# Attention products in 64x32 tiles of TensorE, scores from half-precision parts

## What was changed

Keys, queries, shifts and masks are held, stored and loaded as float16 parts in place of 32-bit ones. Each score block is computed by four 64x32 tiles of TensorE in place of one 64x128 tile, and each output product by two 64x32 tiles, one per half of the keys, in place of one 128x32 tile; the halves go to two banks, which VectorE adds. The score ring has two pairs of banks, the outputs have two pairs. TensorE's order within a tile becomes scores, outputs of the tile before, scores, side piece, with smaller side pieces at other places (`plan`, `side`). VectorE's work within a unit is reordered. The scale of the queries goes from 64 to 4, and a fourth condition is added to the flag of the safe path.

```diff
-CUTS_OF = [0] + [7] * (NQ - 1) + [5] * (UNITS - NQ - 1) + [4]
+CUTS_OF = [0, 7, 8, 8] + [5, 2, 6, 7] * (NC - 2) + [5, 2, 6, 4]
-S_RING = 3
+S_RING = 2
+BANKS = 8
-WAVE_AT = (2, 3, 5, 6, 8, 9)
+SIDES_AT = [((6, 7, 9, 10), (2, 3, 5, 6, 8, 9), (2, 4, 6, 8), (2, 4, 6)),
+            ((2, 4, 6, 7, 9, 10), (2, 4, 5, 7, 9, 10), (2, 4, 6, 8, 10, 11), (2, 4, 5, 7, 8, 10))]
...
-        kst = sb("kst", [P, H // 2, KV + 1], F32)
+        kst = sb("kst", [P, H // 2, KV + 1], F32)[:].bitcast(F16)
-        qparts = sb("qparts", [P, DH, PARTS, CH], F32R)
+        qraw = sb("qparts", [P, DH, PARTS, CH], F32)
+        qparts = qraw[:].bitcast(F16)[:, :, :, 0:CH]
-        amat = nc.alloc_sbuf_tensor_at(f"amat_{layer}", [P, DH, P], F32R, offset=scratch_base)
+        amat = nc.alloc_sbuf_tensor_at(f"amat_{layer}", [P, DH, P], F16, offset=scratch_base)
-        kparts = nc.alloc_sbuf_tensor_at(f"kparts_{layer}", [P, DH, PARTS, KV + 1], F32R, offset=late_base)
+        kparts = nc.alloc_sbuf_tensor_at(f"kparts_{layer}", [P, DH, PARTS, KV + 1], F16, offset=late_base)
...
-        outp = [banks[:, 2 * S_RING + i, :] for i in range(2)]
+        outp = [banks[:, 2 * S_RING + 2 * i:2 * S_RING + 2 * i + 2, :] for i in range(2)]
...
@@ finish(u)
-                nc.vector.tensor_copy(osum, outp[u % 2]).then_inc(out_read, 1)
+                nc.vector.tensor_copy(osum, outp[u % 2][:, 0, :]).then_inc(half_read, 1)
+                dve.wait_ge(half_read, u + 1)
+                nc.vector.tensor_tensor(osum, osum, outp[u % 2][:, 1, :], ALU.add).then_inc(out_read, 1)
...
@@ scores(G)
-                for a in range(2):
-                    stack = slice(HALF * a, HALF * a + STACK)
-                    last = nc.tensor.matmul(score[G % S_RING][0:m, a, :], kst[stack, 2 * q + n % 2, t * P:t * P + m].bitcast(F32R),
-                                            qst[stack, u % Q_RING, n % 2, :].bitcast(F32R), start=True, stop=True,
-                                            tile_position=(HALF * a, 0))
+                for j in range(0, m, GROUP):
+                    wide = min(GROUP, m - j)
+                    for a in range(2):
+                        stack = slice(HALF * a, HALF * a + STACK)
+                        last = nc.tensor.matmul(score[G % S_RING][j:j + wide, a, :], kst[stack, 2 * q + n % 2, t * P + j:t * P + j + wide],
+                                                qst[stack, u % Q_RING, n % 2, :], start=True, stop=True,
+                                                tile_position=(HALF * a, j))
@@ outputs(u, t)
-                for j in range(QH):
-                    last = nc.tensor.matmul(outp[u % 2][GROUP * j:GROUP * (j + 1), :], v[0:m, t, u % NQ, j, :],
-                                            prob[0:m, (u * KT + t) % P_RING, j, :], start=(t == 0), stop=(t == KT - 1),
-                                            tile_position=(0, GROUP * j))
+                for a in range(2):
+                    rows = slice(HALF * a, HALF * (a + 1))
+                    for j in range(QH):
+                        last = nc.tensor.matmul(outp[u % 2][GROUP * j:GROUP * (j + 1), a, :], v[rows, t, u % NQ, j, :],
+                                                prob[rows, (u * KT + t) % P_RING, j, :], start=(t == 0), stop=(t == KT - 1),
+                                                tile_position=(HALF * a, GROUP * j))
@@ the loop over units and tiles
-                    for G in (2 * (u * KT + t) + S_RING, 2 * (u * KT + t) + S_RING + 1):
-                        if G < UNITS * PAIRS:
-                            scores(G)
-                    outputs(u, t)
+                    G = 2 * (u * KT + t) + S_RING
+                    if G < UNITS * PAIRS:
+                        scores(G)
+                    if u or t:
+                        outputs((u * KT + t - 1) // KT, (t - 1) % KT)
+                    if G + 1 < UNITS * PAIRS:
+                        scores(G + 1)
+                    if t in pieces:
+                        side(*pieces[t])
+            outputs(UNITS - 1, KT - 1)
```

More of the change, by code:

```diff
@@ L51 @@
 WSCALE = 64.0
+QSCALE = 4.0
+FAR = 65504.0
+MASKED = 4e9 / FAR
 SAFE_SCORE = 68.0
@@ L210, in attention @@
         score = [banks[:, 2 * i:2 * i + 2, :] for i in range(S_RING)]
-        outp = [banks[:, 2 * S_RING + i, :] for i in range(2)]
+        outp = [banks[:, 2 * S_RING + 2 * i:2 * S_RING + 2 * i + 2, :] for i in range(2)]
+        project = [banks[:, BANKS - 2 + i, :] for i in range(2)]
         turn = [score[0][:, 0, :], score[0][:, 1, :]]
-        pj = [score[1][:, 0, :], score[1][:, 1, :], score[2][:, 0, :]]
-        nrm = score[2][:, 1, :]
+        pj = [banks[:, 2 + i, :] for i in range(3)]
+        nrm = banks[:, 5, :]
         slow_score = [banks[:, 4 * i:4 * i + 4, :].rearrange("p b s -> p (b s)") for i in range(2)]
@@ L243, in attention @@
         on_ready, evac_step = sem("on_ready"), sem("evac_step")
-        wq_high, wq_split, bias_ready, turn_high, m_high = (
-            sem(n) for n in ("wq_high", "wq_split", "bias_ready", "turn_high", "m_high"))
+        wq_high, wq_split, turn_high, m_high = (
+            sem(n) for n in ("wq_high", "wq_split", "turn_high", "m_high"))
         if first:
@@ L300, in side_bank @@
             u = unit_of(name, c, i)
-            return outp[(u + 1) % 2] if u < UNITS else tailbank[at[name, c, i] % len(tailbank)]
+            return outp[(u + 1) % 2][:, at[name, c, i] % 2, :] if u < UNITS else tailbank[at[name, c, i] % len(tailbank)]
         def packed(c, i):
@@ L593, in clear_values @@
                     nc.gpsimd.memset(beside(b), 1.0).then_inc(v_cleared, 1)
+                pool.wait_ge(v_cleared, 2)
+                nc.gpsimd.memset(v[HALF:P, KT - 1], 0.0).then_inc(v_cleared, 1)
+                for b in range(2):
+                    pool.wait_ge(v_cleared, 3 + b)
+                    nc.gpsimd.memset(beside(b)[HALF:KLAST, KT - 1:KT], 1.0).then_inc(v_cleared, 1)
+                pool.wait_ge(v_cleared, 5)
             def load_projection():
@@ L837, in _ @@
                     nc.scalar.activation(prob[0:m, t % P_RING, 2 * (n % 2):2 * (n % 2) + 2, :],
-                                         score[G % S_RING][0:m, :, :], ACT.Exp, scale=0.25 / WSCALE).then_inc(exp_done, 1)
+                                         score[G % S_RING][0:m, :, :], ACT.Exp, scale=0.25).then_inc(exp_done, 1)
             if first:
@@ L951, in _ @@
                     nc.vector.memset(beside(b), 1.0).then_inc(v_cleared, 1)
+                dve.wait_ge(v_cleared, 2)
+                nc.vector.memset(v[HALF:P, KT - 1], 0.0).then_inc(v_cleared, 1)
+                dve.wait_ge(v_cleared, 3)
+                for b in range(2):
+                    nc.vector.memset(beside(b)[HALF:KLAST, KT - 1:KT], 1.0).then_inc(v_cleared, 1)
             if first:
@@ L1163, in out_normalise @@
                                             ALU.subtract, ALU.mult).then_inc(on_ready, 1)
-                if first and c < NC - 1:
-                    add_norm(c)
             def add_norm(c):
@@ L1242, in _ @@
                     cuts(u, 0, 1)
+                    if ahead and u:
+                        normalise(c + 1)
+                    cuts(u, 1, 4)
                     if done:
                         add_projection(c - 1, 0)
-                    if ahead and u:
-                        normalise(c + 1)
-                    cuts(u, 1, CUTS)
+                    cuts(u, 4, CUTS)
                 if first and q == 1:
+                    cuts(u, 0, 1)
                     if done:
@@ L1284, in _ @@
                         claim_late()
+                    if done and ahead:
+                        untangle(c + 1, 0)
+                        untangle(c + 1, 1)
+                    if done and c + 2 < NC:
+                        query_statistics(c + 2)
                     if done:
-                        if ahead:
-                            untangle(c + 1, 0)
-                            untangle(c + 1, 1)
                         add_projection(c - 1, 0)
@@ L1304, in _ @@
                         split_query(c + 1, 1)
+                    if not done:
+                        query_statistics(c + 2)
+                        normalise(c + 2)
                     if done:
@@ L1308, in _ @@
                         take_wave(c - 1, 0)
-                    if c + 2 < NC:
+                    if done and c + 2 < NC:
                         normalise(c + 2)
@@ L1585, in begin, with project_out @@
                 return side_bank(name, c, i)
-            def project_out(c, i, n):
-                if n == 0:
+            def project_out(c, i, n, k):
+                if n == 0 and k == 0:
                     begin("out", c, i)
@@ L1594, in project_out @@
                 tokens = slice((2 * i + n) * P, (2 * i + n + 1) * P)
-                for k in range(DH):
-                    last = nc.tensor.matmul(bank[:, n * D:(n + 1) * D], packed(c, k)[:, tokens], wo[:, k, :], start=(k == 0), stop=(k == DH - 1))
-                if n:
```

(72 more changed lines are left out.)

124 lines of the change are left out of this document (60 added, 64 removed).

## The computation

```python
def attention_ref(xq, ctx, mask, wq, bq, wk, bk, wv, bv, wo, bo):   # both layers
    q, k, v = xq @ wq + bq, ctx @ wk + bk, ctx @ wv + bv
    q, k, v = split_heads(q), split_heads(k), split_heads(v)          # 16 heads of 16
    score = einsum('bhqd,bhkd->bhqk', q, k) / sqrt(16) + masked(mask)
    alpha = softmax(score, axis=-1)
    return einsum('bhqk,bhkd->bhqd', alpha, v).merge_heads() @ wo + bo

x = x + attention_ref(layernorm(x), ctx, mask0, ...)    # layer 0
x = x + moe_ref(layernorm(x), ...)                      # 2 shared experts, 2 of 8 routed
x = x + attention_ref(layernorm(x), ctx, mask1, ...)    # layer 1
x = x + sqrt((xn @ cos(theta + noise))**2 + (xn @ sin(phi + noise))**2)   # xn = layernorm(x)
```

## Where the time went without the edit

| | |
|---|---|
| time, median of 3 | 1334.84 us |
| profiled execution | 1336.68 us, span 1334.6 us |
| PE (TensorE) busy | 1284.8 us, 96% |
| ACT (ScalarE) busy | 1036.2 us, 78% |
| DVE (VectorE) busy | 739.6 us, 55% |
| mean granted TensorE clock | 0.979 |
| ACT busy, 100 to 400 us (layer 0 attention) | 289.06 of 300 us |
| ACT busy, 970 to 1270 us (layer 1 attention) | 284.18 of 300 us |

### Its profile

One profiled execution on the slowest core, in us unless ns is written; L12 is line 12 of the kernel. 1 busy time (PEld: TensorE's weight loads), 2 busy tenths in 40 slices (PEclk: granted clock), 3 DMA queues, 4 the chain that ended last, 5 costly groups with the idle time before them and its releaser, 6 DMA issues. The chain is left out here.

```text
span 1334.6 us, 27239 instructions
## 1 busy us (share of the span) xinstructions
PE 1284.8 (96%) x9750; PEld 611.6 (46%) x9750; DVE 739.6 (55%) x1622; ACT 1036.2 (78%) x1482; POOL 179.6 (13%) x220
## 2 busy tenths in 40 slices
PE   7999999999999999998999999889999999999995
PEld 5422233332332457667999999542223223323322
DVE  5246577577467586446666666635433544433346
ACT  3699999999999853542666666359899999999993
POOL 4111120020020110332000000244210000000000
PEclk9999999999999999999999999879899999999997
DMA  8567744534537151312343343544210110110001
GB/s 219 136 200 235 235 127 152 179 101 152 183 96 241 68 180 35 107 52 92 81 144 111 114 135 107 127 129 117 72 55 1 52 33 1 36 48 1 1 1 63
DMA packets 105888, 140.78 MB, mean 105 GB/s; under 512 B 24915, under 2 KB 77522, under 8 KB 105790
## 3 DMA queue, kind: packets, MB, share of 16 engines
q1 hardware_dynamic: 88368, 102.13, 25.4%
q0 software_dynamic: 9888, 29.76, 7.0%
q10 hardware_dynamic: 7534, 7.57, 1.9%
HBM read 77.11 MB, written 51.69 MB: 97 GB/s over the span
## 5 line engine op out<-in xcount | busy, mean ns | idle before, releaser
L837 ACT ACTIVATE prob<-banks 128x1024 f32<-128x1024 f32 (+1 forms) x832 | 769.6, 1072 | 40.5 <-PE banks L1555 37.8
L1569 PE MATMUL banks<-prob,v 128*32 128x512 f32 (+1 forms) x3328 | 447.1, 609 | 3.0 <-issue 1.9
L1555 PE MATMUL banks<-zone,kst 52*128 52x512 f32 (+1 forms) x1664 | 337.1, 469 | 4.1 <-ACT prob L837 2.4
L1555 PEld LDWEIGHTS banks<-zone,kst 52*128 52x128 f32 (+1 forms) x1664 | 138.3, 181 | 347.2 <-ACT prob L837 308.7
L2169 PE MATMUL banks<-xsT_d,w 128*128 128x128 f16 x1776 | 124.9, 220 | 3.2 <-issue 2.9
L1569 PEld LDWEIGHTS banks<-prob,v 128*32 128x32 f32 (+1 forms) x3328 | 65.6, 108 | 131.5 <-issue 108.6
L2169 PEld LDWEIGHTS banks<-xsT_d,w 128*128 128x128 f16 x1776 | 109.8, 99 | 12.5 <-issue 8.9
L2180 PE MATMUL banks<-w,hh 128*128 128x256 f16 x592 | 107.3, 273 | 0.0
L1079 DVE RECIPROCAL late<-late 128x512 f32<-128x512 f32 x31 | 104.0, 3353 | 1.1
L1976 DVE TENSOR_TENSOR hl<-hid,hh 128x128 f16<-128x128 f32 x296 | 83.3, 291 | 32.8 <-ACT hh L1907 25.2
L1903 ACT ACTIVATE hid<-banks,b 128x128 f32<-128x128 f32 x222 | 74.6, 369 | 26.0 <-PE banks L2169 22.1
(11 more groups left out here) (270 smaller groups left out, 1284.7 us busy)
## 6 DMA issues: line engine op xcount, KB each, us to landing
weight_parts<-late SPq DMA_DIRECT2D x54, 256.0 KB, 3.2
w<-weight_parts POOLq DMA_DIRECT2D x24, 512.0 KB, 3.8
zone<-q_parts SPq DMA_DIRECT2D x180, 64.0 KB
late<-in_L_ffn_W_r SPq DMA_DIRECT2D x43, 256.0 KB, 4.0
kst<-kparts SPq DMA_DIRECT2D x88, 100.1 KB
q_parts<-qparts SPq DMA_DIRECT2D x16, 512.0 KB, 3.9
weight_parts<-more SPq DMA_DIRECT2D x26, 256.0 KB, 3.3
slot_rows<-late POOLq DMA_DIRECT2D x14, 384.0 KB, 4.1
```

Of the source, the lines that this page charges most:

```text
L837: nc.scalar.activation(prob[0:m, t % P_RING, 2 * (n % 2):2 * (n % 2) + 2, :], score[G % S_RING][0:m, :, :], ACT.Exp, scale=0.25 / WSCALE). ...
L1555: last = nc.tensor.matmul(score[G % S_RING][0:m, a, :], kst[stack, 2 * q + n % 2, t * P:t * P + m].bitcast(F32R), qst[stack, u % Q_RING, n ...
L1569: last = nc.tensor.matmul(outp[u % 2][GROUP * j:GROUP * (j + 1), :], v[0:m, t, u % NQ, j, :], prob[0:m, (u * KT + t) % P_RING, j, :], star ...
```

## Timing with the edit

Change in run time: -0.49%.

The changed kernel took 1329.5 us (median of 7 runs, 1324.22 to 1331.15), beside 1333.79 us for the kernel before in the same comparison. The ratio is 0.9951, with a 95% interval of 0.9934 to 0.9967: faster by 0.49%. The forecast was 1311 us.

A forecast was written before the change was run, and what follows sets the result against it. The prediction took ScalarE's exponentials to bound the attention loops. 1334.8 us minus 24 (loops), minus 2 (ahead of them), plus 1 (end) gave about 1310; it predicted 1311 us, 8 times in 10 between 1291 and 1338.

The forecast's parts named there:

- ScalarE bounds the loops, and only its 37.8 us of waits for scores can be won: Both attention loops: ScalarE's exponentials are the bound; only its idle time, 13.4 and 24.4 us, can be won.
- TensorE's weight loads wait 0.84 us per tile for ScalarE: Attention loops: loads for the next scores sit 0.84 us idle per tile until ScalarE frees a score bank.
- TensorE's work per tile falls from 1.9 to 1.5 us: Attention loops: half-precision score pairs take 0.25 instead of 0.45 us, outputs stay near 1.0 us, leaving room for side pieces.
- Two score buffers are enough, and a side piece eats the margin: Score ring, three buffers to two: second scores end 1.65 us after an exponential, inside 1.85 us; side pieces eat that margin.
- 14 of the 37.8 us stay, so 24 us are won: Both attention loops: about 14 us of ScalarE's 37.8 us idle time is kept, giving minus 24 us.
- The sum: Whole kernel: 1334.8 - 24 - 2 + 1, about 1310 us.
- Minus 2 us ahead of the loops, plus 1 us at the end: Smaller key parts and cheaper bound products save 2 us, a guess; VectorE's second output pass costs 1 us in the last unit.
- The way to the slower side, eight tiles that do not run abreast: Attention loops: outputs take 1.3 us, each of 416 key tiles overshoots by 0.1 us, about 1376 us; chance of slower 0.18.

## Looking back

### Why the direction was right and the size wrong

The measured outcome, 0.49% faster, is the difference of two causes. Layer 1's attention loop won 20.2 us (412.1 to 391.9 us), because both attention products have one tile shape: TensorE needs 1.30 us a key tile where it needed 1.65 us, and with both old shapes put back that loop took 413.4 us. Layer 0's loop lost 10.9 us (396.3 to 407.2 us), because of VectorE's new number of weight cuts per unit and the later side pieces it waits for. With the old numbers of cuts alone put back the kernel took 1318.8 us, and with the side pieces of the first chunk at their old places as well 1314.3 us, beside 1329.5 us as changed and 1333.8 us before.

Point by point:

- **ScalarE bounds the loops, and only its 37.8 us of waits for scores can be won.** Right in layer 1, where the waits went from 24.4 to 1.2 us. Of the 20.2 us there, about 4.4 us can be had by VectorE's order alone: the kernel before with only layer 1's chunk-2 statistics moved behind the evacuation of the queries had a loop of 407.7 us.
- **TensorE's weight loads wait 0.84 us per tile for ScalarE.** Wrong. The same 0.84 us stands in rows whose releaser is "issue", and in all three kernels with an old shape. It fits the time in which outputs of another tile shape run before the next product's weights can be loaded; with one shape those loads start 0.18 us ahead of their product, beside the running outputs. A wait whose length never changes, whatever is named as the releaser, points at the engine itself.
- **TensorE's work per tile falls from 1.9 to 1.5 us, because half precision takes a pair of scores from 0.45 to 0.25 us; the outputs stay near 1.0 us whatever their tiles.** The fall of 0.4 us was near the 0.35 us measured, but for the wrong reason, which is luck. 0.45 and 1.9 us were added from busy times that overlap; from start to start it was 0.33 us a pair and 1.65 us a tile. Half precision with the old shapes gave 1.54 us a tile, some 0.12 us less than before, and with the new schedule and two score buffers 1357.4 us, slower than before. The rest of the saving is in one shape for both products. With one product in the old shape, whichever of the two, the outputs held TensorE 0.99 to 1.02 us in place of 0.86 us, the scores 0.32 to 0.35 us in place of 0.22 us, and the kernel took 1367 us. The Trainium skill, "TensorEngine Tiling (Array Packing)", section "Key Properties", says that a change of the tiling mode drains TensorE, while different tiles of one mode work in parallel. This trace agrees: a start behind a product of another shape came 0.10 to 0.16 us later than behind one of the same.
- **Two score buffers are enough, and a side piece eats the margin.** Right as built: 1.2 us of waits in layer 1. The margin comes from the shapes: with the old ones the loop took 413.4 us. With each score product made twice the loop of layer 1 took 446.7 us, 2.15 us a tile, so two buffers forgive little once TensorE is near ScalarE's pace.
- **14 of the 37.8 us stay, so 24 us are won.** This is the step that failed: the loops gave 9.3 us in place of 24. Layer 1 alone gave 20.2 us, but layer 0 kept not a part of its 13.4 us of waits but 23.4 us. The sum has no term for VectorE's new numbers of cuts and for the later places of the side pieces that it waits for; both stood at nothing, without a reason. VectorE was busy 55% of the time, but it works in order: eight cuts in a unit in place of seven, a wait of 3.9 us for query pieces placed at tiles 6 and 8 in place of 2 and 3, and then waits of 8.4 and 3.9 us for weight loads, in place of one of 7.0 us, made it read a unit's output at 168.5 us in place of 154.0 us. Those weight loads stood in the DMA queue behind the loads of queries, which the later pieces had delayed. The output projection of that unit stands at a fixed place among TensorE's scores, so TensorE stood 9.8 us and ScalarE 10.4 us. With numbers and places undone layer 0's loop took 393.2 us, and the time was 20 us under before. That is close to the 24 us of the sum, but not by its parts: in the profiled executions layer 0's loop gave 3.2 us and layer 1's 21.3 us.
- **Minus 2 us ahead of the loops, plus 1 us at the end.** The first did not come: the stretches ahead of the first loop and between the loops together moved by +0.3 us. The tail grew by 1.8 us, but it was 1.5 us shorter in the run with the old numbers of cuts, which does not touch it, so its size is uncertain by about that.
- **The way to the slower side, eight tiles that do not run abreast.** It did not happen: the outputs in sixteen instructions held TensorE 0.86 us from their start to that of the next scores, where eight had held it 0.99 us.

What stays open:

- Why one small shape alone is some 10 us slower than none (1367 us against 1357 us). From the start of a tile's first scores through the outputs to its second scores took 1.34 us with one old shape and 1.32 us with two; over the 208 tiles of a loop that is an estimated 4 us a layer, if every tile waits for it. The loops were 5.3 and 5.6 us longer in layer 0, 1.9 and 5.6 us in layer 1.
- What half precision is worth in time. No run has three score buffers with it, or 32-bit scores in the small tiles, and the share of the third buffer was not separated from that of the new order.
- The 3.82 us wait that is left in layer 0 without the new numbers and places. In that trace VectorE waited 6.85 us for a weight load, then read a side piece until 179.5 us, and TensorE's outputs went on at 179.6 us: the same kind of delay, read from the trace and tested by no run.

### What to carry to other kernels

When two products alternate on TensorE, try them in the same tile shape, even if it doubles the instructions; here one of them alone in it was slower than none. Before moving work on an engine that is half idle, follow what it hands on in order: a late read of one output can stop the bounding engine, if a product that needs it has a fixed place in TensorE's stream. Compare a named wait with the same wait elsewhere before believing who ends it.

### What the runs showed of the hardware that I had not expected

- 32-bit score operands were nearly as fast as half-precision ones: from the start of two pairs to the outputs it took 0.66 us, and 0.54 us in half precision with the same tiles.
- The granted clock fell in the 9.8 us in which TensorE stood. The windows of the kernel after, by engine as busy us and count, then the granted clock, DMA share and GB/s:

```profile
160.00:172.00 12.00, 5.00 (x112) 1.35 (x104) 6.97 (x13) 7.18 (x8) 0.00 (x0) 0.95 0.84 288
172.00:184.00 12.00, 8.15 (x101) 2.62 (x102) 11.55 (x22) 4.69 (x5) 3.70 (x2) 0.63 0.20 61
184.00:196.00 12.00, 10.77 (x210) 3.56 (x217) 8.08 (x14) 11.94 (x14) 0.00 (x0) 1.00 0.72 223
```

  A mean of 0.63 is a stretch partly at the 1.2 GHz level. Cut finer:

```profile
168.00:170.00 2.00, 0.00 (x0) 0.00 (x0) 1.91 (x6) 0.00 (x0) 0.00 (x0) 1.00 0.66 199
...
172.00:174.00 2.00, 0.00 (x0) 0.00 (x0) 2.00 (x1) 0.00 (x0) 0.00 (x0) 0.50 0.44 157
...
178.00:180.00 2.00, 2.00 (x25) 0.59 (x10) 1.79 (x5) 0.89 (x2) 0.78 (x1) 0.50 0.13 41
182.00:184.00 2.00, 1.92 (x49) 0.63 (x34) 1.96 (x3) 1.95 (x3) 0.82 (x1) 1.00 0.23 54
```

  The clock fell to the 1.2 GHz level while TensorE stood. TensorE worked again from 175.76 us, at that level up to 180 us, and was back at the 2.4 GHz level from 182 us. The first outputs in that stretch took 1.93 us in place of 1.04 us, and ScalarE waited another 1.11 and 0.56 us behind the 10.41 us; how much of that is the clock's, and not the next side pieces', was not separated.
